# GNN kernel: slot and bias products in four column groups, six window columns, an uneven split of the gathered tiles

## The diff under test

The products with w2 (four, one for each group of four input features) went one after the other into the same 16 rows of PSUM; now each goes into its own column group (32 rows), and so do the four with b2. The 128 rows are folded to 16 by the product that turned them anyway, whose second operand is now a fourfold identity. A tile has six window columns instead of seven, so a chunk has 84 slots instead of 98. The sums have one PSUM bank instead of two, and the picks five instead of four. Even chunks gather six tiles and pick eight as before, odd ones gather five and pick nine. The second key's product covers 12 node tiles (192 columns) and not 13, and the picked products lie as (tile, low value, feature) and not (tile, feature, low value), so that the reduction over the low value reads with a stride of 16.

```diff
@@ -20,15 +20,15 @@
 
 LS = NT + 1
 AC = NT * P
-W = 18
-
-POOL_T = (6, 6)
+W = 16
+
+POOL_T = (6, 5)
 PE_MAX = CH - min(POOL_T)
 POOL_MAX = max(POOL_T)
 PAIRS = (PE_MAX + 1) // 2
 KEYS, LOWS = 2, 13
 EC = PE_MAX * P
-WIN = 7
+WIN = 6
 SLOTS = CH * WIN
 SPAN = 64
 BLK = 458
...
@@ -77,14 +77,14 @@
         hidden_ring = [carve(CW) for s in range(4)]
         key_row = [carve(EC // 2).bitcast(f16) for s in range(4)]
         key_hot = [carve(KEYS * EC // 2).bitcast(bf16) for s in range(2)]
-        picked = carve(PE_MAX * FEAT * LOWS).rearrange("p (j f b) -> p j f b", f=FEAT, b=LOWS)
+        picked = carve(PE_MAX * FEAT * LOWS).rearrange("p (j b f) -> p j b f", f=FEAT, b=LOWS)
         xsrc_rows = [carve((CH + 1) * FEAT) for s in range(4)]
         xsrc = [row.rearrange("p (j f) -> p j f", f=FEAT) for row in xsrc_rows]
         window_all = carve(CHUNKS * SLOTS)
         low_hot = carve(CHUNKS * PE_MAX * (LOWS + 1) // 2).bitcast(bf16).rearrange("p (j b) -> p j b", b=LOWS + 1)
         window = [carve(SLOTS) for s in range(2)]
         sums_sb = [carve(TW + XC) for s in range(2)]
-        msg_sb = [carve(SLOTS, FEAT) for s in range(2)]
+        msg_sb = [carve(SLOTS) for s in range(2)]
         slots_sb = [carve(FEAT, SLOTS) for s in range(2)]
         place = [carve(SPAN, SLOTS) for s in range(2)]
         x1 = carve(NT * FEAT).rearrange("p (t f) -> p t f", f=FEAT)
...
@@ -146,8 +145,9 @@
         wih = sb("wih", [FEAT, GATES])
         bih = sb("bih", [P, GATES])
         bhh = sb("bhh", [P, GATES])
-        w2q = sb("w2q", [128, 4, FEAT])
-        b2_rows = sb("b2_rows", [P, 4, FEAT])
+        w2q = sb("w2q", [P, 4, HIDDEN])
+        b2_rows = sb("b2_rows", [P, 4, HIDDEN])
+        fold = sb("fold", [P, FEAT])
         iota = sb("iota", [P, SPAN])
         iota_h = sb("iota_h", [P, 2 * P], bf16)
         iota_l = sb("iota_l", [P, 2 * LS * WIN], bf16)
@@ -173,7 +173,7 @@
         bank = [psum[i // 2][:, (i % 2) * 512:(i % 2) * 512 + 512] for i in range(8)]
         adj_sum = [bank[u][:, 0:LS * W].rearrange("p (l n) -> p l n", n=W) for u in range(PER)]
         mlp_bank, base_bank, xw_bank, count_bank = bank[4:6], bank[4:6], bank[6], bank[7]
-        sum_bank, slot_bank, place_bank, pick_bank = bank[0:2], bank[2], bank[3], bank[4:8]
+        sum_bank, slot_bank, place_bank, pick_bank = bank[0], bank[2], bank[3], bank[4:8] + bank[1:2]
 
         tables = [None] + [nc.dram_tensor(f"table_dram{k}", [P, NT * FEAT], f32).ap() for k in range(1, 5)]
         rows = [None] + [t.rearrange("p (t f) -> (p t) f", f=FEAT) for t in tables[1:]]
...
@@ -472,13 +470,13 @@
                 act.wait_ge(summed, c + (1 + g * CHUNKS))
                 if later(c, 2):
                     act.wait_ge(slotted, c + (g * CHUNKS - 1))
-                nc.scalar.activation(sums_sb[s], sum_bank[s][:, 0:TW + XC], ACT.Copy).then_inc(sums_copied, 1)
+                nc.scalar.activation(sums_sb[s], sum_bank[:, 0:TW + XC], ACT.Copy).then_inc(sums_copied, 1)
 
             def copy_msg(g, c, s):
                 act.wait_ge(slotted, c + (1 + g * CHUNKS))
                 if later(c, 2):
                     act.wait_ge(slot_turned, c + (g * CHUNKS - 1))
-                nc.scalar.activation(msg_sb[s], slot_bank[0:FEAT, 0:SLOTS], ACT.Copy).then_inc(msg_copied, 1)
+                nc.scalar.activation(msg_sb[s], slot_bank[:, 0:SLOTS], ACT.Copy).then_inc(msg_copied, 1)
 
             def copy_slots(g, c, s):
                 act.wait_ge(slot_turned, c + (1 + g * CHUNKS))
@@ -707,11 +705,11 @@
                     dve.wait_ge(pick_done, pairs_until(g, c) + (j // 2 + 1))
                     low = low_hot[:, ds(c * PE_MAX + j, m), 0:LOWS]
                     nc.vector.tensor_tensor(
-                        picked[:, j:j + m, :, :], pick_bank[j // 2][:, 0:m * LOWS * FEAT].rearrange("p (j f b) -> p j f b", j=m, f=FEAT),
-                        low.rearrange("p j (o b) -> p j o b", o=1).to_broadcast([P, m, FEAT, LOWS]), ALU.mult
+                        picked[:, j:j + m, :, :], pick_bank[j // 2][:, 0:m * LOWS * FEAT].rearrange("p (j b f) -> p j b f", j=m, f=FEAT),
+                        low.rearrange("p j (b o) -> p j b o", o=1).to_broadcast([P, m, LOWS, FEAT]), ALU.mult
                     ).then_inc(picked_low, pair_count(s, j))
                 dve.wait_ge(picked_low, pairs_until(g, c) + PAIRS)
-                nc.vector.tensor_reduce(xsrc[r][:, POOL_T[s]:CH, :], picked[:, 0:mine, :, :], AX.X, ALU.add).then_inc(xsrc_ready, 1)
+                nc.vector.tensor_reduce(xsrc[r][:, POOL_T[s]:CH, :], picked[:, 0:mine, :, :].rearrange("p j b f -> p j f b"), AX.X, ALU.add).then_inc(xsrc_ready, 1)
 
             def split(of, to, left, made, link):
                 link(nc.vector.tensor_copy(to(0), of))
@@ -783,8 +781,7 @@
             for ph in range(DEG, GRU2 + 1):
                 g = ph - GRU1
                 if ph >= GRU1:
-                    by_feature = table_all.rearrange("p (a b) f -> p a f b", a=KEYS)
-                    split(by_feature, lambda k: parts[:, k, :, :, :], picked[:, 0:KEYS, :, :], parts_ready, link)
+                    split(table, lambda k: parts[:, k, :, :], z, parts_ready, link)
                     link(nc.vector.memset(acc, 0.0))
                     dve.wait_ge(gates_kept, g + 1)
                     link(nc.vector.tensor_tensor(gate_h, gate_h, over_nodes(bhh[:, :], NT), ALU.add))
@@ -874,7 +871,6 @@
                     nc.vector.tensor_scalar(stat[:, :, :], count[:, :, :], 1.0, None, ALU.max)
                     nc.vector.tensor_scalar(var[:, :, :], count[:, :, :], 1.0, None, ALU.add).then_inc(sqrt_in, 1)
                     dve.wait_ge(sqrt_out, 1)
-                    nc.vector.memset(table_all[:, NT:KEYS * LOWS, :], 0.0)
                     link(nc.vector.reciprocal(dinv[:, :, :], var[:, :, :]))
                     link(nc.vector.reciprocal(inv_deg[:, :, :], stat[:, :, :]))
                     link(nc.vector.tensor_tensor(table, y[:, :, :],
@@ -1008,17 +1004,18 @@
                 for j in range(CH - POOL_T[s]):
                     if j % 2 == 0 and later(c, 1):
                         pe.wait_ge(picked_low, pairs_until(g, c) + (j // 2 + 1 - PAIRS))
-                    to = pick_bank[j // 2][:, (j % 2) * LOWS * FEAT:(j % 2 + 1) * LOWS * FEAT]
-                    for a in range(KEYS):
+                    at = (j % 2) * LOWS * FEAT
+                    for a, (t0, t1) in enumerate(((0, LOWS), (LOWS, NT))):
                         for k in range(3):
-                            last = mm(to, key_hot[s][:, a * EC + j * P:a * EC + (j + 1) * P], parts[:, k, a, :, :],
-                                      start=(a == 0 and k == 0), stop=(a == KEYS - 1 and k == 2))
+                            last = mm(pick_bank[j // 2][:, at:at + (t1 - t0) * FEAT], key_hot[s][:, a * EC + j * P:a * EC + (j + 1) * P],
+                                      parts[:, k, t0:t1, :], start=(a == 0 and k == 0), stop=(a == KEYS - 1 and k == 2),
+                                      skip_group_check=True)
                     if j % 2 == 1 or j == CH - POOL_T[s] - 1:
                         last.then_inc(pick_done, pair_count(s, j))
 
             def window_sums(g, c, s, r, n):
-                if later(c, 2):
-                    pe.wait_ge(sums_copied, c + (g * CHUNKS - 1))
+                if later(c, 1):
+                    pe.wait_ge(sums_copied, c + g * CHUNKS)
                 pe.wait_ge(gathered[g][r], n * (16 * POOL_T[s]))
                 pe.wait_ge(window_copied, c + (1 + g * CHUNKS))
                 pe.wait_ge(xsrc_ready, c + (1 + g * CHUNKS))
@@ -1027,12 +1024,12 @@
                 for j in range(CH):
                     win = xwin[s][:, j * WIN * FEAT:(j + 1) * WIN * FEAT].rearrange("p (n i) -> p n i", i=FEAT)
                     for q in range(4):
-                        mm(sum_bank[s][q * 32:(q + 1) * 32, j * QW:(j + 1) * QW],
+                        mm(sum_bank[q * 32:(q + 1) * 32, j * QW:(j + 1) * QW],
                            hidden_ring[r][:, j * HIDDEN:(j + 1) * HIDDEN], win[:, :, q * 4:(q + 1) * 4],
                            start=True, stop=True, tile_position=(0, 32 * q))
                 for j in range(CH):
                     q, at = j % 4, TW + j // 4 * WIN
-                    last = mm(sum_bank[s][q * 32:(q + 1) * 32, at:at + WIN], xsrc_rows[r][:, j * FEAT:(j + 2) * FEAT],
+                    last = mm(sum_bank[q * 32:(q + 1) * 32, at:at + WIN], xsrc_rows[r][:, j * FEAT:(j + 2) * FEAT],
                               window[s][:, j * WIN:(j + 1) * WIN], start=True, stop=True, tile_position=(0, 32 * q))
                 last.then_inc(summed, 1)
 
@@ -1040,15 +1037,15 @@
                 pe.wait_ge(sums_copied, c + (1 + g * CHUNKS))
                 if later(c, 1):
                     pe.wait_ge(msg_copied, c + g * CHUNKS)
-                to = slot_bank[0:FEAT, 0:SLOTS]
                 part = sums_sb[s][:, 0:TW].rearrange("p (m r) -> p r m", r=4)
                 for r in range(4):
```

(38 more changed lines are left out.)

## The program it belongs to

```python
# x [3125,16], 103125 edges (src, dst) sorted by dst, edge_attr [103125,13]
x = layernorm(x + gcn(gcn(x).relu()))            # gcn: x @ W, degree-normalised sum over edges, + b
w = (relu(edge_attr @ w1[13,32] + b1) @ w2[32,256] + b2).reshape(-1, 16, 16)
h = x
for _ in range(2):                                # two gated passes
    m   = einsum('ei,eio->eo', h[src], w)         # a message of 16 per edge
    agg = segment_sum(m, dst) / max(deg, 1)
    h   = gru_cell(agg, h)
out = layernorm(x + h)
```

## Baseline

| | |
|---|---|
| time, median of 3 runs | 1401.4 us (1399.68 to 1403.81) |
| the profiled execution | 1402.22 us, span 1400.4 us |
| busy over the span | PE 1234.6 us (88%), DVE 1136.6 us (81%), ACT 308.0 us (22%), POOL 771.9 us (55%) |
| busy in 600 to 840 us, of 240 us | PE 232.8 us, DVE 206.87 us, ACT 33.86 us, POOL 183.25 us; granted clock 1.00 |
| indirect gathers (L429) | 696, 1109 ns each on average |
| key comparison on DVE (L681) | 128x1024, 232 of them, 483 ns each |
| chain that ended last, by engine | PE 45%, POOL 23%, issue 14%, ACT 7%, DVE 7% |

### Profiler output for the unedited kernel

How to read it: one execution, slowest core, us unless ns; L and a number is a source line. 1 busy time by engine, 2 the same in 40 slices (tenths; PEclk the granted TensorE clock), 3 DMA queues, 4 the chain that set the end, 5 groups by cost and what they waited for, 6 DMA issues and landing times.

```text
span 1400.4 us, 66551 instructions
## 1 busy us (share of the span) xinstructions
PE 1234.6 (88%) x26926; PEld 1045.9 (75%) x26927; DVE 1136.6 (81%) x1959; ACT 308.0 (22%) x762; POOL 771.9 (55%) x700
## 2 busy tenths in 40 slices
PE   2877787675899999999999996999999999999994
PEld 1555555564788888888888875888888888888884
DVE  8888899636888888888888874888888888888873
ACT  0766667400111111111111111011111111111111
POOL 0000000002777777777777761777777777777760
PEclk9999999887999999999999995999999999999995
DMA  2222222202232222222222211232222222222200
GB/s 59 79 85 81 79 85 81 85 17 73 59 69 64 62 62 62 62 62 64 69 67 62 62 37 50 51 65 64 62 62 68 68 64 62 62 62 64 73 16 7
DMA packets 75982, 87.10 MB, mean 62 GB/s; under 512 B 18600, under 2 KB 60417, under 8 KB 75905
## 3 DMA queue, kind: packets, MB, share of 16 engines
q1 hardware_dynamic: 53632, 80.22, 19.3%
q0 software_dynamic: 22272, 5.75, 5.4%
HBM read 71.30 MB, written 14.60 MB: 61 GB/s over the span
## 4 chain that ended last, share of the span: by engine, by line
PE 45%; POOL 23%; issue 14%; ACT 7%; DVE 7%; ACTq 2%; DMA 1%; DVEq 1%; POOLq 0%; SPq 0%
POOL arena L429 23%; PE psum L1014 19%; ACT arena L457 7%; PE psum L1046 7%; PE psum L1030 6%; PE psum L1002 3%; PE psum L1035 2%; PE psum L1154 2%; DVE rings L640 1%; ACTq L450 1%; PE psum L1059 1%; PE psum L990 1%; PE psum L1050 1%; PE psum L941 1%; PE psum L984 1%
## 5 line engine op out<-in xcount | busy, mean ns | idle before, releaser
L429 POOL DMA_INDIRECT arena<-table_dram,arena x696 | 771.7, 1109 | 587.1 <-DVE arena L673 340.8
L1014 PE MATMUL psum<-rings,arena 128*128 128x208 bf16 x5568 | 522.0, 254 | 6.2 <-DVE arena L681 5.8
L1014 PEld LDWEIGHTS psum<-rings,arena 128*128 128x128 bf16 x5568 | 493.1, 98 | 19.7 <-issue 6.5
L709 DVE TENSOR_TENSOR arena<-psum,arena 128x416 f32<-128x416 f32 x464 | 251.6, 585 | 34.4 <-PE psum L1014 27.6
L736 DVE TENSOR_TENSOR arena<-arena 128x1568 f32<-128x1568 f32 x116 | 207.9, 1792 | 19.1 <-issue 8.9
L714 DVE TENSOR_REDUCE arena<-arena 128x128 f32<-128x1664 f32 x116 | 218.8, 1886 | 4.0
L1046 PE MATMUL psum<-arena,w2q 128*16 128x98 f32 x928 | 180.8, 350 | 1.7 <-issue 1.7
L1030 PE MATMUL psum<-arena 128*32 128x28 f32 x12992 | 169.0, 197 | 14.3 <-DVE arena L736 8.6
L457 ACT ACTIVATE arena<-psum 128x468 f32 x272 | 159.2, 585 | 69.0 <-ACT arena L457 41.9
L1030 PEld LDWEIGHTS psum<-arena 128*32 128x32 f32 x12992 | 142.6, 109 | 32.3 <-issue 21.5
L1046 PEld LDWEIGHTS psum<-arena,w2q 128*16 128x16 f32 x928 | 94.3, 109 | 45.0 <-issue 1.8
(11 more groups left out here) (155 smaller groups left out, 850.4 us busy)
## 6 DMA issues: line engine op xcount, KB each, us to landing
arena<-keys_dram SPq DMA_DIRECT2D x116, 256.0 KB, 3.4
arena<-hidden_dram SPq DMA_DIRECT2D x116, 224.0 KB, 2.6
hidden_dram<-fresh SPq DMA_DIRECT2D x68, 192.0 KB, 1.9
arena<-table_dram,arena POOLq DMA_INDIRECT x696
edges_sb<-in_edge_t SPq DMA_DIRECT2D x68, 78.0 KB
table_dram<-rings SPq DMA_DIRECT2D x4, 200.0 KB, 1.9
fresh<-in_dst SPq DMA_DIRECT2D x1, 408.0 KB
gidx<-in_src SPq DMA_DIRECT2D x1, 408.0 KB
```

Source lines behind the costliest of these rows:

```text
L429: pool.indirect_dma_start(out=xsrc[r][:, j, :], out_offset=None, in_=rows[ph], in_offset=bass.IndirectOffsetOnAxis(ap=idx[r][:, j:j + 1], ...
L709: nc.vector.tensor_tensor(picked[:, j:j + m, :, :], pick_bank[j // 2][:, 0:m * LOWS * FEAT].rearrange("p (j f b) -> p j f b", j=m, f=FEAT) ...
L1014: last = mm(to, key_hot[s][:, a * EC + j * P:a * EC + (j + 1) * P], parts[:, k, a, :, :], start=(a == 0 and k == 0), stop=(a == KEYS - 1 a ...
```

## Timing with the edit

Change in run time: -2.4%.

The changed kernel took 1367.09 us (median of 4 runs, 1365.99 to 1367.48) against 1400.54 us before: a ratio of 0.9761, 95% interval 0.9735 to 0.9786. The profiled execution has a span of 1364.2 us.

A forecast was written before the change was run, and what follows sets the result against it. GpSimd and TensorE were taken as full at 8.3 us a chunk, GpSimd binding next at about 7.9 us. 116 chunks x 0.4 to 0.45 us, about 50 us off, gave 1350 us, range 1325 to 1380.

The forecast's parts named there:

- the step on the reduction: VectorE's reduction of picked products in the gated passes: reading with a stride of 16 runs at the plain rate, nothing charged.
- What bound the kernel before: In the gated passes GpSimd, its gathers and gaps filling the whole stretch, and TensorE are both full; VectorE about 7.2 us.
- TensorE's relief: Slot products in four column groups side by side in the gated passes: about 0.35 us a chunk for 1.43.
- The widening: VectorE's widening in the gated passes shrinks by a seventh of 1793 ns, 0.25 us.
- the way to the other side: Strided reduction out of SBUF runs at half rate, VectorE 9.3 us a chunk, about 1500 us; slower given 0.08.
- Who binds after the change: GpSimd binds the gated passes next at 7.75 us a chunk, about 7.9 us with stretching and waits.
- The chunk before: A chunk of the gated passes takes about 8.3 us between 1000 and 1240 us; 0.4 to 0.45 us would come off.
- The first stages: Stages ahead of the gated passes: no gain counted; about 50 us expected, from the 116 chunks of the passes.
- The time: Whole kernel: 1350 us, range 1325 to 1380; faster by over 0.3% given 0.88.

## Review

### Why the time fell in the range although the step on the reduction failed

The main cause of the measured outcome is a balance of three amounts, each the difference of two measured kernels. Six window columns alone take the kernel from 1403.3 to 1357.3 us (-46 us). Column groups and the uneven split with its fifth bank, with the old layout of the picks (tile, feature, low value), which the reduction reads contiguously, take it to 1297.25 us (-60 us more). The new layout (tile, low value, feature), with the table's 26th tile dropped, takes it back up to 1367.09 us (+70 us), as VectorE's reduction over 1664 elements goes from 1886 to 2977 ns and VectorE fills 238.97 of 240 us. That leaves 36 us; the pair that was measured together, 1400.54 and 1367.09 us, differs by 33 us.

- **What bound the kernel before** was read as GpSimd and TensorE, both, and the runs bear it out, with six window columns in place of the seven of the kernel before. With six gathers kept, the column groups gave nothing (1358.9 against 1357.3 us). With the uneven split, which moves half a tile a chunk from GpSimd to TensorE, but no column groups, the kernel took 1386.57 us. Only both together gave 1297.25 us. The last two kernels have one bank for the sums and five for the picks; what the banks are worth by themselves was not tried.
- **TensorE's relief** was sized rightly: 1.43 us of w2 products became 0.36 us, for an estimate of 0.35 us.
- **The widening** fell from 1793 to 1540 ns, the 0.25 us that was forecast.
- **The reduction was the step that failed.** The prediction took a reduction with a stride of 16 that ran at the plain rate, 655 ns for 480 elements, and charged nothing for the new one. It measured 1.1 us more for eight tiles and 1.2 us more for nine. With the picks' layout in PSUM kept and the stride moved from the reduction's read to the multiplication's write, the reduction was back at 1886 ns, so the stride is what cost it. The row of 655 ns reads PSUM and sums 3 elements at a time, the new reduction reads SBUF and sums 13; that the memory makes the difference is argued and not shown, as no run changed it alone. A row of the kernel before had the price for SBUF: in the splitting of the table, the subtraction that reads 416 elements with a stride of 16 out of SBUF (L718) took 863 ns, and the one that reads as many contiguously (L720) 592 ns. Groups of DVE, whole span, of the kernel before:

```profile
L718 DVE TENSOR_TENSOR arena<-rings 128x416 f32<-128x416 f32 x2 | 1.7, 863 | 0.1
L720 DVE TENSOR_TENSOR arena<-arena,rings 128x416 f32<-128x416 f32 x2 | 1.2, 592 | 0.1
```

  The 0.27 us for 416 elements come, for 1664, to an estimate of 1.08 us; 1.09 us were measured. The prediction named a slow reduction as the way to the other side, at half rate and 1500 us. The rate was 1886 / 2977 = 0.63 of the plain one, and VectorE went to 8.1 us a chunk (8.5 in the first pass) and not to 9.3. The Trainium skill, "SBUF — State Buffer", in the note on cachelines under Door 1: The DMA port swizzle, says that accesses within a line of 16 bytes run at full bandwidth and crossing to a new line costs; this case's stride is 64 bytes, and the trace agrees.
- **Who binds after the change** was therefore named wrongly. The prediction said GpSimd at 7.75 us a chunk; it was VectorE. GpSimd looked as full as before (191.5 us busy and 50.0 us of gaps in 240 us), but that was stretching and not work: with the contiguous reduction a gather took 1053 ns where it takes 1168 ns here, and GpSimd did its gathers in chunks of 7.6 us.
- **The chunk before** was read as 8.3 us. It took 8.5 us in the first pass and 8.4 us in the second, so the kernel had more to give than the 0.4 to 0.45 us that were counted: with the contiguous reduction a chunk took 7.9 and 7.6 us.
- **The first stages were left out.** The prediction looked for the whole gain in the gated passes. The constant that counts window columns also sizes the adjacency products, copies and one-hots: 19 us came off before the first gather (339.7 to 320.6 us). The passes gave 17 us in place of some 50 us.
- **The time** fell 17 us above the forecast of 1350 us. That it came so near was luck: a gain that was not counted (19 us ahead of the passes) met a cost that was not counted. The kernel with the contiguous reduction, to which the same reasoning applies, took 1297.25 us, 53 us less than that forecast.

### What to carry to other kernels

When a change has several parts, follow each constant through every stage that uses it, and each layout through every instruction that reads or writes it: here a window width bought 20 us in a stage that nobody was looking at, and a layout that took 16 of 208 columns off half of TensorE's products cost VectorE 1.1 us a chunk. Take the rate for a strided access from a row with the same memory on the same side: the row out of PSUM showed no cost, and a row out of SBUF in the same trace, 863 ns for 592, had it. And where two engines run level, relieve both or neither; then the third, with 7.2 us of 8.3 us, is the next limit and must not be the one that pays.

### What the runs showed of the hardware

- A float32 reduction of VectorE out of SBUF took 1886 ns contiguously and 2977 ns with a stride of 64 bytes (1664 elements), 2103 and 3335 ns for 1872. A float32 multiplication of 416 elements took 570 ns when it wrote SBUF contiguously and 890 ns with a stride of 52 bytes on the write. A reduction of 480 elements out of PSUM with a stride of 64 bytes took 655 ns, as much as another instruction, a contiguous product of 480 out of PSUM (654 ns).
- A gather that GpSimd begins during VectorE's widening, a product of two SBUF tensors, is held up until after the widening: the 60 of the changed kernel ended 0.8 to 1.3 us after the widening's end. For one that begins just before it the moment matters. In the changed kernel 52 that began 0.04 to 0.08 us before took 2.5 to 2.9 us, while eight that began up to 0.06 us before, in the variant with six gathers, column groups and contiguous reduction, took the usual 0.94 us. The timeline of the changed kernel, VectorE's line and GpSimd's:

```profile
1006.47 1.54 DVE L734 TENSOR_TENSOR arena<-arena 128x1344 f32<-128x1344 f32 x1
```

```profile
1006.40 2.52 POOL L427 DMA_INDIRECT arena<-table_dram,arena  x1 [0.30 <-issue]
1009.22 0.94 POOL L427 DMA_INDIRECT arena<-table_dram,arena  x1 [0.30 <-issue]
```

  The widening ends at 1008.01 us and the gather at 1008.92 us, 2.52 us for the usual 0.94. The 176 gathers that lie wholly beside a reduction, which has one SBUF input, took 0.94 to 0.95 us. The Trainium skill, "GPSIMD Engine Reference", in its table of TRN2 values, has the SBUF interfaces shared with VectorE, with contention when VectorE has two SBUF inputs; the trace agrees.
- This makes a busy GpSimd a poor witness: in the changed kernel the index copy (L671) that releases gathers stands right ahead of the widening, and GpSimd filled its time at 8.1 us a chunk as it did at 7.6 us in the variant with the contiguous reduction. The waits of its neighbour told these cases apart: VectorE waited 48.3 us for gathered rows in the variant where GpSimd alone set the pace (six gathers, column groups, contiguous reduction), and not at all in the changed kernel. The sign is one-sided: with six columns alone, where TensorE was full as well (234.76 of 240 us), VectorE did not wait for gathered rows in 1000 to 1240 us either, at the same time of 1357.3 us. How a gather released elsewhere than ahead of the widening would run was not tried.
